# Holding SyncE's copies of weights and constants until the first sequence's table rows have landed

**Trace summary.** The page is one execution under the profiler, slowest core; times in us unless marked ns, Lnnn a source line. Parts: engine busy times, 40 slices in busy tenths (PEclk is TensorE's granted clock), DMA queues, the critical chain, the costliest instruction groups (busy, mean ns, idle before and its releaser), DMA issues.

```text
span 610.6 us, 8748 instructions
## 1 busy us (share of the span) xinstructions
PE 542.2 (89%) x3356; PEld 224.2 (37%) x3356; DVE 367.8 (60%) x682; ACT 272.5 (45%) x343; POOL 197.3 (32%) x130
## 2 busy tenths in 40 slices
PE   0197889999979899999999989999999999799687
PEld 0122234434444333344334432335443334335332
DVE  3425658987645878666677854453676857572431
ACT  0053453345746432586334363666444235425133
POOL 6478420020130321113211970011836105707310
PEclk9998997999976999989999999999999999989879
DMA  8411041300130350003100130000005000000002
GB/s 172 108 26 22 1 79 20 59 3 1 25 57 2 98 121 3 2 1 106 35 1 2 48 94 2 0 1 2 2 3 137 1 1 2 1 2 0 18 1 53
DMA packets 16290, 20.03 MB, mean 33 GB/s; under 512 B 8973, under 2 KB 10029, under 8 KB 16113
## 3 DMA queue, kind: packets, MB, share of 16 engines
q1 hardware_dynamic: 15224, 18.42, 13.0%
q0 software_dynamic: 1024, 1.05, 0.9%
HBM read 13.48 MB, written 1.26 MB: 24 GB/s over the span
## 4 chain that ended last, share of the span: by engine, by line
PE 66%; DVE 11%; POOL 7%; ACT 5%; issue 4%; SPq 4%; DMA 2%; POOLq 0%; ACTq 0%; DVEq 0%
PE sums_ps L889 16%; PE slot L860 11%; PE slot L1043 6%; PE sums_ps L912 6%; POOL hs L439 5%; PE slot L971 5%; PE slot L993 4%; SPq L368 4%; PE slot L1078 3%; DVE mx L692 2%; PE slot L1093 2%; PE slot L867 2%; PE slot L875 2%; PE slot L1094 2%; PE slot L935 2%
## 5 line engine op out<-in xcount | busy, mean ns | idle before, releaser
L692 DVE TENSOR_REDUCE mx<-slot 128x2 f32<-128x1024 f32 (+3 forms) x80 | 87.2, 1116 | 32.9 <-PE slot L898 17.5
L432 POOL TENSOR_TENSOR rstd<-veps,minus_half 128x8 f32<-128x8 f32 (+1 forms) x20 | 41.5, 2077 | 196.0 <-DVE veps L664 85.0
L860 PE MATMUL slot<-tp,w_s 64*128 64x512 f32 (+1 forms) x320 | 91.2, 653 | 1.8 <-DVE ql L771 1.2
L542 ACT ACTIVATE work<-slot 128x1024 f32<-128x1024 f32 (+1 forms) x80 | 72.3, 938 | 35.7 <-PE slot L898 22.8
L757 DVE TENSOR_TENSOR work<-work,slot 128x1024 f32<-128x1024 f32 x48 | 58.6, 1221 | 47.4 <-ACT work L560 46.5
L560 ACT ACTIVATE work<-slot 128x1024 f32<-128x1024 f32 x48 | 48.9, 1024 | 81.5 <-PE slot L860 81.4
L889 PE MATMUL sums_ps<-work,w 128*64 128x512 f32 x256 | 72.1, 654 | 0.0
L462 POOL TENSOR_TENSOR gx<-gx,tp 128x512 f32<-128x512 f32 x32 | 42.5, 1352 | 86.7 <-DMA gx<-gate_rows 86.5
L473 POOL TENSOR_TENSOR sums<-sums,work 128x1024 f32<-128x1024 f32 x24 | 58.3, 2428 | 5.5 <-ACT work L581 4.0
L1043 PE MATMUL slot<-gx,w_s 64*128 64x512 f32 (+1 forms) x256 | 51.1, 609 | 4.6 <-DVE ka L777 1.8
L971 PE MATMUL slot<-ks,qs 48*128 48x512 f32 (+3 forms) x192 | 42.8, 470 | 8.3 <-DMA ks<-rope_a 6.4
(11 more groups left out here) (140 smaller groups left out, 710.2 us busy)
## 6 DMA issues: line engine op xcount, KB each, us to landing
gx<-gate_rows SPq DMA_DIRECT2D x64, 128.0 KB, 3.0
w_s<-in_wcat SPq DMA_DIRECT2D x2, 1042.0 KB, 10.5
qs<-rope_b SPq DMA_DIRECT2D x32, 64.0 KB, 2.4
ks<-rope_b SPq DMA_DIRECT2D x16, 64.0 KB, 2.5
qs<-rope_a SPq DMA_DIRECT2D x16, 64.0 KB, 2.4
out<-hs SPq DMA_DIRECT2D x8, 128.0 KB, 2.3
hs<-in_table,idx POOLq DMA_INDIRECT x32, 2.5
ks<-rope_a SPq DMA_DIRECT2D x8, 64.0 KB, 2.3
```

The source lines that it names most:

```text
L542: act.activation(dst[:, :, 0:n], slot[:, :, 0:n], ACT.Exp, scale=0.25).then_inc(emptied_by(b, name), 1)
L692: dve.tensor_reduce(mx[:, b % 2, :, heads[0]:heads[0] + n, blk, c], slot[:, :, 0:n * w].rearrange("p g (s w) -> p g s w", s=n), AX.X, ALU. ...
L860: ins = pe.matmul(slot[0:w.shape[1], c, :], w, src[D * c:D * c + D, :], start=True, stop=stop, skip_group_check=True, tile_position=(D * c ...
```

**Timings so far.**

| | before |
|---|---|
| median of 3 runs | 609.11 us (608.23 to 609.84) |
| the profiled execution's own time | 612.52 us |
| its span in the trace | 610.6 us |
| granted TensorE clock, mean | 0.955 |
| TensorE busy in 0 to 15, 15 to 30, 30 to 46, 46 to 66 us | 0.00, 2.43, 16.00, 14.80 us |
| TensorE busy over the span | 542.2 us (89%) |
| GpSimd busy in 30 to 46 us | 12.27 us |
| DMA share, and rate, in 0 to 15 us | 0.82, 169 GB/s |
| the same in 15 to 30 us | 0.46, 115 GB/s |

**Reference program.**

```python
h = take(W.T, x, axis=0) * (x != 0)              # 4 x 1024 rows of a 4360 x 64 table
h = h + attention(layernorm(h))                  # plain self-attention, no weights
h = h + rope_attention(rmsnorm(layernorm(h)*ln1_w)) @ wo.T   # 4 heads, 2 kv heads, causal
h = h + moe(rmsnorm(h)*ln2_w)                    # 8 experts, best 2 by softmax
h = h + attention(layernorm(h), Wq, Wk, Wv)
h = h + ffn(layernorm(h), router, W1, W2)        # 32 experts, best 1
```

**Modification.** One wait is added to SyncE's program, between the copy of the identity matrix and that of the norms' weights. `gathered[0]` counts 16 for each of the T = 8 gathers of sequence 0. Everything behind it in SyncE's queue, the weights and all 17 constants, is issued after that wait.

```diff
             sp.dma_start(idx[:], a["x"]).then_inc(signal["idx_loaded"], 16)
             sp.dma_start(ident[:], a["ident"]).then_inc(signal["ident_loaded"], 16)
+            sp.wait_ge(gathered[0], 16 * T)
             sp.dma_start(lnw[:], a["lnw"]).then_inc(signal["w_loaded"], 16)
             for half in range(2):
                 sp.dma_start(w_s[D * half:D * half + D, :], a["wcat"]).then_inc(signal["w_loaded"], 16)
```

**Forecast.** The prediction took sequence 0's last gather and GpSimd's back-to-back chain behind it to bound the start, with the rest running as before but 5.1 us earlier. 609.1 - 5.1 = 604.0 us, taken as 604.3, between 602.8 and 607.6 us.

**Effect.** New time over old: 0.991, so faster.

| | before | after |
|---|---|---|
| median (14 runs each) | 609.84 us (607.22 to 615.22) | 604.89 us (602.08 to 610.14) |
| ratio to before, 95% interval | | 0.991 (0.9882 to 0.9938) |
| the profiled execution's own time, its span | 612.52, 610.6 us | 606.45, 604.5 us |
| granted TensorE clock, mean | 0.955 | 0.957 |
| TensorE busy over the span | 542.2 us | 542.0 us |

The kernel became faster by 0.9%: the interval, 0.0062 to 0.0118, times 609.8 us is 3.8 to 7.2 us. TensorE's busy time and mean clock are nearly unchanged, so the time came out of idle time.

The account below looks back on a forecast made before the run.

Parts of the forecast that it names:

- The size of the gain: Sequence 0's last gather, at the start, should take about 2.57 us in place of 7.63 us, 5.1 us less.
- GpSimd moves as one block: GpSimd works back to back through powers and gathers, so its chain moves 5.1 us earlier, power for sequence 1 to 42.1 us.
- Copies end at about 35.7 us, and VectorE starts sequence 1 at about 36: Copies started at 15.0 us take 20.7 us beside sequence 1's gathers; VectorE, waiting for all constants, starts sequence 1 afterwards.
- slowed gathers as a second possibility: If contention costs sequence 1's gathers 5.1 us, VectorE starts at 38.8 us and veps comes at 41.6 us, still in time.
- Nothing is given back there: At sequence 1's start, veps is ready at 38.8 us, 3.3 us before GpSimd comes to it, so no gain is lost.
- the prediction's way to no gain: Slowed copies end some 8 us later, at 44 us; veps for sequence 1 comes at 46.8 us; time 609 us; within 0.3%: 0.09.
- Scaling the weights only moves against other gathers: VectorE's scaling of the weights falls beside different gathers than before, with no cost counted in the forecast time.

**Why the prediction was right, and where its reason was off.**

**Main cause.** In the kernel before, the last of sequence 0's eight gathers was issued at 12.34 us into DMA engines that 3.8 MB of weights and constants (the sum of the sizes in the profile's list of DMA issues) kept full, and took 7.63 us. With the copies held back it takes 2.43 us. All eight were slowed: they took 11.2 us (the first) down to 7.6 before, and 2.3 to 2.6 after. VectorE waits for all eight before it masks a row, so nothing can be computed before the last one lands, and GpSimd's chain behind it has no slack, so the 5.1 us reach the end: 609.84 to 604.89 us. Three fills of a scratch tile put in front of the first masking, with the copies still held back, moved GpSimd's power for sequence 1 (its raising of that sequence's variances to the power -0.5) by 7.0 us and the time by 7.0 us, to 611.86 us. Its first masking came 1.56 us later than in the kernel before, and its time was 2.2 us above that kernel's (interval 0.4 to 3.8 us). So the early start is the whole gain within the noise, and it passes through about one for one. The trace agrees with the Trainium skill, "DMA: Bandwidth & Descriptors", section "Issuing engines are not separate DMA queues": transfers started by SyncE and by GpSimd run on the same 16 DMA engines and interleave. How evenly they do is another matter, and stands in the last section.

**The size of the gain.** The prediction took the uncontended gather from sequence 1 (2.57 us from issue to VectorE's start) and reckoned 5.1 us. VectorE's first mask moved from 20.07 to 14.99 us, 5.08 us. That this is so close is in part luck: 7.63 us ends at the landing and 2.57 us at VectorE's start, 0.1 us behind it, and like for like the gather gained 5.2 us; but it was also issued 0.11 us later than before (12.45 against 12.34 us), as the indices landed later. Time: 604.3 us predicted, 604.89 measured. The prediction started from 609.1 us, the median of three runs, and added 0.3 us without saying for what; the kernel before has a median of 609.84 us over 14 runs. The drops compare as 4.8 us predicted and 4.95 measured.

**GpSimd moves as one block.** Power for sequence 1 was predicted for 42.1 us and started at 42.10.

**Copies end at about 35.7 us, and VectorE starts sequence 1 at about 36.** The DMA engines were full until 35 us, and VectorE started at 36.17. But the prediction's reason was off. It let the wait for the constants set that start and named slowed gathers as a second possibility, at 5.1 us. With the wait for the constants moved to the first use of one, VectorE started just as long after the last gather (5.14 against 5.04 us), and the time stayed at 604.69 us. The slowed gathers alone hold it there; that the constants would have let it go at nearly the same time is possible, as their landing is not in the trace. Contention cost the gathers 2.5 us (5.04 - 2.57), half of the bound that the prediction used.

**Nothing is given back there.** Predicted slack 3.3 us, measured 3.1 us (`veps`, the variances that VectorE hands over, at 38.96, GpSimd at 42.10 us). Beyond the slack the delay is paid in full: with the copies held until sequence 1's rows had landed, VectorE waited for the constants until 53.74 us, 17.6 us later, power for sequence 1 came 14.6 us later, and the kernel took 621.33 us in its one run, its span 14.9 us longer than that of the change. Part of that may be TensorE's clock, which was granted at 0.50 for some 5 us when it started again. So the prediction's way to no gain was real in kind; it needed the copies to end 8 us later than they did.

**Scaling the weights only moves against other gathers.** The prediction expected no cost from that, and this held to 0.01 us. Issuing a gather normally occupies GpSimd for 0.94 us. Before, one gather ran beside VectorE's writing of `xd` (what TensorE starts the first attention from) and its scaling of the weights; this is the timeline of the kernel before:

```profile
25.18 3.24 POOL L439 DMA_INDIRECT hs<-in_table,idx  x1 [0.19 <-issue]
26.23 2.06 DVE L652 TENSOR_SCALAR w_s<-w_s,lnw 128x224 f32<-128x224 f32 x2
```

It cost 3.24 - 0.94 = 2.30 us extra. In the change two gathers share the same cost, 2.03 us beside `xd` and 2.16 us beside the scaling: 1.09 + 1.22 = 2.31 us extra. The Trainium skill, "SBUF — State Buffer", section "SBUF: two separate sides", has a cause for it: GpSimd cannot write a gather's descriptors while VectorE runs an operation in a 2-port mode, as they share a pair of ports. The row of the gather at 28.67 us, which is 2.16 us long beside a scaling of 2.08 us that began 0.03 us before it, agrees. For an operation like the writing of `xd`, with both inputs in SBUF, the section "Who interferes with whom" of that page of the Trainium skill says that it contends with a GpSimd instruction that reads SBUF; only for the writing of descriptors by themselves does it infer that they are not held up. A gather takes its row numbers from the SBUF tile `idx`. Here the gather beside the writing of `xd` took 2.03 us, but it always stands right behind GpSimd's power, so that row alone would prove little; another gather, at 51.32 us beside a VectorE addition of two SBUF tensors (51.09 to 51.78 us), took 1.28 us and ended 0.8 us behind that addition. Such operations do hold up a gather's issuing; whether by its reading of `idx` or by its descriptors no run here shows.

**Not in the prediction.** The profiled pair shows another 1.0 us gained between 42 and 200 us, 0.35 us of it by the end of GpSimd's two powers behind the last gathers (55.40 + 4.54 = 59.94 us, before 62.48 + 2.90 = 65.38 us, 5.44 us earlier). It is no part of the effect that can be counted on. From GpSimd's power for sequence 1 to the store of `gate_rows` at about 200 us the kernel before took 155.1 us and that of the change 154.0, but the run with the three fills took 152.7, and one with the weights issued at once and only the constants held took 152.8. So this stretch varies by over 2 us between profiled executions. TensorE's mean granted clock in 42 to 200 us (0.90 before, 0.91 after) does not account for it, and its cause stays open. With only the constants held, power for sequence 1 came 3.4 us earlier than in the kernel before, and the median fell by 1.9 us; its interval (1.1 to 4.3 us) leaves open whether that is spread or a later loss.

**What to carry to other kernels.**

A small transfer on which the whole chain hangs should not be in flight together with megabytes that nobody needs yet. Look at the time of the last small transfer against the same transfer later in the trace: the difference is the gain, if the engine behind it has no slack. Then reckon where the held-back bytes end and what waits for them. Here 20 us of copies fitted in front of their first binding use with 3.1 us to spare, and holding them for one sequence longer turned a gain of 5 us into a loss of 12, in one run.

**What the runs showed of the hardware that was not expected.**

Gathers and copies do not share the DMA engines evenly. The bytes of each queue show it. In the kernel of the change, GpSimd issued six gathers of sequence 1 between 20.1 and 27.4 us, and its queue moved no byte from 20 to 28 us, while SyncE's moved 1.59 MB, by the sizes most of it the two 1 MB copies of the weights. From 28 to 34 us, when the rest of the constants was in flight, the gathers moved 0.20 MB, the bytes of six gathers, and in 34 to 35 us, as SyncE's bytes ended, another 0.09. The same shows at the start with the weights issued at once: 0.03 of the gathers' 0.26 MB moved before 13 us, and 0.21 MB in 13.4 to 15 us, when the weights were through. Why gathers stand still beside the large copies was not tested.

So a gather's time depends on what is in front of it and on when it is issued. The first gather of sequence 0, issued at 3.4 us beside the weights, took 11.2 us in the kernel before and 11.1 with the weights alone. The last took 7.63 us with weights and constants, 4.16 us with the weights alone, and 2.43 us with neither. Sequence 1's last gather took 5.04 us to VectorE's start when issued 4 us before the copies ended.
